# A decoder layer in one launch: expert weights fetched as one block, and value sums handled per batch of eight heads

## The diff under test

Gate, up and down weights of an expert lie in one tile, side by side, and one fetch brings all three (384 KB). The down matmuls read the fetched buffer; TensorE loads no register any more. The fetch into a buffer now waits for the down matmuls of its last user instead of the gate and up matmuls. The sums over values, the copy of them, their transposition and the copy back are one step for both halves of a batch in place of one for each half. The strings of ORDER are new for all engines.

```diff
@@ ORDER, all five strings @@
...
-        guw = sb("guw", [D, E, 2, F])
+        wts = sb("wts", [D, E, 2 * F + FB * D])
+        guw = wts[:, :, 0:2 * F].rearrange("d e (s f) -> d e s f", s=2)
-        dwT = sb("dwT", [128, E, FB, D])
+        dwT = wts[:, :, 2 * F:2 * F + FB * D].rearrange("p e (k d) -> p e k d", k=FB)
...
-        uT = [sb(f"uT{i}", [HG * VW, S]) for i in range(2)]
+        uT = [sb(f"uT{i}", [HG * VW, 2, S]) for i in range(2)]
-        expert_w = [sb(f"expert_w{i}", [D, 2, F]) for i in range(AHEAD)]
+        expert_w = [sb(f"expert_w{i}", [D, 2 * F + FB * D]) for i in range(AHEAD)]
...
-            "u": [((part, k), "TA") for k in range(HALVES) for part in ("u", "uT")],
+            "u": [((part, b), "TA") for b in range(G) for part in ("u", "uT")],
...
@@ SyncE @@
-                        sp.wait_ge(*gu_ps(n - AHEAD))
-                    sp.dma_start(expert_w[n % AHEAD][:], guw[:, bass.ds(e, 1), :, :].rearrange("d a s f -> d (a s) f"))\
+                        sp.wait_ge(*y_ps(n - AHEAD))
+                    sp.dma_start(expert_w[n % AHEAD][:], wts[:, bass.ds(e, 1), :].rearrange("d a w -> d (a w)"))\
...
@@ TensorE, step "u" @@
-                    pe.wait_ge(*cmat_out(i))
-                    for h in range(HG):
-                        ins = pe.matmul(score_bank(i)[h * VW:(h + 1) * VW, 0:S], vaug[p][:, (k // 2) * H + h0 + h, :],
-                                        cmat[i % 2][:, h, :], start=True, stop=True)
-                    ins.then_inc(u_ps.sem, 1)
+                    pe.wait_ge(*cmat_out(i + 1))
+                    for half in range(2):
+                        for h in range(HG):
+                            ins = pe.matmul(score_bank(i)[h * VW:(h + 1) * VW, half * S:(half + 1) * S],
+                                            vaug[p][:, b * H + half * HG + h, :], cmat[half][:, h, :], start=True, stop=True)
+                    ins.then_inc(u_ps.sem, 2)
...
@@ TensorE, step "uT" @@
-                    pe.wait_ge(*uT_out(i))
-                    pe.transpose(score_bank(i)[:, 128:256], uT[i % 2][:], ident[:]).then_inc(uback_ps.sem, 1)
+                    pe.wait_ge(*uT_out(i + 1))
+                    for half in range(2):
+                        ins = pe.transpose(score_bank(i)[:, (2 + half) * S:(3 + half) * S], uT[step[1] % 2][:, half, :], ident[:])
+                    ins.then_inc(uback_ps.sem, 2)
...
@@ TensorE, steps "xT", "gu" and "down" @@
-                    if q == 0:
-                        pe.wait_ge(*routed(u, "owner"))
-                    e = pe.value_load(owner[u % 2][0:1, k:k + 1], min_val=0, max_val=E - 1)
-                    owners[n] = e
-                    e = owners.pop(n)
-                                        dwT[:, bass.ds(e, 1), f, :].rearrange("f a d -> f (a d)"),
+                                        expert_w[n % AHEAD][:, 2 * F + f * D:2 * F + (f + 1) * D],
...
@@ ScalarE @@
-                    act.copy(uT[i % 2][:], score_bank(i)[:, 0:S]).then_inc(uT_out.sem, 1)
+                    act.copy(uT[b % 2][:].rearrange("v k s -> v (k s)"), score_bank(i)[:, 0:2 * S]).then_inc(uT_out.sem, 2)
-                    act.copy(u_sb[p][:, k * HG:(k + 1) * HG, :].rearrange("s h d -> s (h d)"),
-                             score_bank(i)[:, 128:256]).then_inc(u_out.sem, 1)
+                    act.copy(u_sb[p][:, b * H:(b + 1) * H, :].rearrange("s h d -> s (h d)"),
+                             score_bank(i)[:, 2 * S:4 * S]).then_inc(u_out.sem, 2)
```

More of the change, by code:

```diff
@@ L31 @@
 ORDER = {
[L32 to L49, removed]
@@ L50 @@
-    "S": "lcllllbbbblxxlxbbbbxbbybxbbbybbxbbybbbbybbbbbyxxyxbbbbxbbybbxbbybfxbbfbybbxbbybbxbbybbbybxbbxbbybyxb"
-         "bbbxbbybbxbbybbxbfbyfbbbbybfyyfff",
+    "T": "apaaaapppppapappjpppppppppajqajmaaamamujaumqamumumqumauajqaauauaqqmjmamjmuahumqhumuhaqmjhuamuaahuaum"
+         "ajqmqamjumuauqhumqhmahjumuahmqajahuauaqjrmmmmuahuamuqhumqhmuhaamjhaauuaauqjmamamuxmugqjghmauhujmqdhg"
+         "umuadghqxmjhuamuamqdmamuguadqguahudmqghamdghxjmdghdgmauhdgdgxujqrdgdgdgdguaxujqdmgmdgmdamgdagaaxuhgd"
+         "guadmqdaghdumudhqjmuhaumxqjgguhdgjuqdgxmdgdgdmgmdgxumdgudhqgmduhgdmguhqxmdggdhdgmdghxudgdgurdgdgxqdg"
+         "dgduudgxgddggdgdgxdhdgegdgdedexhggedgdgxedgdhdgehdggxedgdedghedgxgedodggedgdgxededgegdgodgxedgdgdedg"
+         "eedoeeeoeeeoeeeoeeeeeoo",
@@ new lines @@
+    "A": "aaaaapappppppppppppajajmaamaaumuammumunmumauajauaunamamjammuhumhumunhamjhuamuaauhunmaamjamumuuhunmhm"
+         "ahumjhuamjaahuunammmamuahuwmuhunmhmuhaamhjaauuaunjamammuxumgghmauhunmjhdumuagdhgxmjhuamunmadmmuguaau"
+         "gdhuamdnghmdghxmdghdgmauhdgdgxudgdgdjgdguxunajwdmgmdgmdamgdagaxuagdhgudamdghdumundhmuhuamxgjgdguhunj"
+         "dgxmdgdgdmgmdgxumdgudhgmdufhgdmgunhxmfdggdhdgmdghxudgdgudgdgxdgdgduwudngxgddggdgdgxdhdgegdgddexhgged"
+         "gdgxedgdhdghdggxedgdedghedgxgdfdggedfgdgxededwgfgdgdgxedgdgdedgedeeeeeeeeeeefff",
@@ new lines @@
+    "V": "pvappppaiaiavjjjqaqvaqqanqqanjqqjnavqnqajnqaqqaqhnhjqjqnhanhqvaqnjqqnanqahqnjhqjhjqhrnrqnaqvnqaqwahn"
+         "qqhaqwhnjqhjanvjaqqnanqaqgghjnqqjnqhhqgghjvnqqanqqnggaqnghaqhganhgghrggrggjqqwjgngjqgqwgngngaaggqqag"
+         "hnqqahnhqqjfgjggnhgfqfgngqnggffgqqgffffhgfqgqhjngghgnghrggrggqqgwgwngggnggnggeggeehggggefghfgefhggff"
+         "gefffghrggeffefggeffgfgfwewgoggoegegggeoeeeoefefofeefefoeefeffoffof",
+    "G": "vcccavkkkjkankkvjknknaknkjvnkknankkkjvwnksnssssanskksvsjknnkaknjkvnknknakwkssssjsnsnsksssksvsanfkkff"
+         "fjknfnffffkfnwsssssnssnsefffffffffffffewfefefefffefffefefff",
@@ L52 @@
+    "S": "lcllllbbbblxxxlbbxbbybbxbbybbxbbybbbbybbbbybbbyxxxbbxbbybbxbbybfbxbfbybbxbbybbxbbybbbbybbbbyxxbbbyxb"
+         "bxbbybbxbbybbxbbfybfbbbyfbbbyyfff",
 }
@@ L943, in ab @@
                 elif step[0] == "u":
-                    k = step[1]
-                    i, h0 = g * HALVES + k, HG * (k % 2)
-                    if k == 0:
+                    b = step[1]
+                    i = g * HALVES + 2 * b
+                    if b == 0:
                         pe.wait_ge(*vc_out(g))
-                    pe.wait_ge(*cmat_out(i))
-                    for h in range(HG):
-                        ins = pe.matmul(score_bank(i)[h * VW:(h + 1) * VW, 0:S], vaug[p][:, (k // 2) * H + h0 + h, :],
-                                        cmat[i % 2][:, h, :], start=True, stop=True)
-                    ins.then_inc(u_ps.sem, 1)
-                elif step[0] == "uT":
-                    i = g * HALVES + step[1]
-                    pe.wait_ge(*uT_out(i))
-                    pe.transpose(score_bank(i)[:, 128:256], uT[i % 2][:], ident[:]).then_inc(uback_ps.sem, 1)
+                    pe.wait_ge(*cmat_out(i + 1))
[4 more added lines that the diff above has]
+                    ins.then_inc(u_ps.sem, 2)
+                elif step[0] == "uT":
+                    i = g * HALVES + 2 * step[1]
+                    pe.wait_ge(*uT_out(i + 1))
+                    for half in range(2):
+                        ins = pe.transpose(score_bank(i)[:, (2 + half) * S:(3 + half) * S], uT[step[1] % 2][:, half, :], ident[:])
+                    ins.then_inc(uback_ps.sem, 2)
                 elif step == "x2T":
@@ L977, in ab @@
                     pe.matmul(psM[:], x2T[:, i, :], aw[:], start=True, stop=True).then_inc(hid_ps.sem, 1)
-            owners = {}
             def c(u, step):
@@ L1023, in c @@
                             ins = pe.matmul(psG[n % 2][:, c0:c0 + S],
-                                            expert_w[n % AHEAD][:, s, f * 128:(f + 1) * 128],
+                                            expert_w[n % AHEAD][:, s * F + f * 128:s * F + (f + 1) * 128],
                                             xsT[j % 2][:, i, :], start=True, stop=True)
@@ L1086, in prep @@
                     act.wait_ge(prep_out, n)
-                    act.activation(dwT[:, 2 * item[1]:2 * item[1] + 2, :, :].rearrange("f e k h -> f (e k h)"),
-                                   ps[:], ACT.Copy, scale=0.5).then_inc(prep_out, 1)
+                    act.activation(wts[:, 2 * item[1]:2 * item[1] + 2, 2 * F:2 * F + FB * D],
+                                   ps[:].rearrange("f (e w) -> f e w", e=2), ACT.Copy, scale=0.5).then_inc(prep_out, 1)
             def ab(g, step):
@@ L1150, in ab @@
                 elif step[0] == "u":
[L1151 to L1155, removed]
-                    act.copy(uT[i % 2][:], score_bank(i)[:, 0:S]).then_inc(uT_out.sem, 1)
+                    b = step[1]
+                    i = g * HALVES + 2 * b
+                    act.wait_ge(*u_ps(i + 1))
+                    if i >= 4:
+                        act.wait_ge(*uback_ps(i - 3))
+                    act.copy(uT[b % 2][:].rearrange("v k s -> v (k s)"), score_bank(i)[:, 0:2 * S]).then_inc(uT_out.sem, 2)
                 elif step[0] == "uT":
[L1158 to L1161, removed]
+                    b = step[1]
+                    i = g * HALVES + 2 * b
+                    act.wait_ge(*uback_ps(i + 1))
+                    if b == 0 and g >= 2:
```

(4 more changed lines are left out.)

## What the kernel has to compute

```python
x = layernorm(x + attn(x, Wq, Wk, Wv))
# cross attention (mLSTM form); q = x, k = v = ctx, heads of 16 features
D = exp(log_D - max_log_D)                     # decay matrix per head, lower triangle
C = (qh @ kh.T / sqrt(dh)) * D
norm = maximum(abs(C.sum(-1)), exp(-max_log_D))
h = (C / (norm + EPS)) @ vh                    # sums over values
x = layernorm(x + headnorm(h) * out_w)
# experts
gate_hidden = einsum('nh,erh->ner', x, W_A)
scores = sqrt(sum(gate_hidden ** 2, -1)); topk_scores, topk_idx = top_k(scores, 2)
g = einsum('ner,efr->nef', gate_hidden, W_B);  up = einsum('nh,efh->nef', x, W_up)
y = einsum('nef,ehf->neh', silu(g) * up, W_down)
x = layernorm(x + einsum('neh,ne->nh', y, w_full))
```

## Baseline

| what | value |
|---|---|
| time, median of 3 runs | 512.73 us (509.2 to 516.14) |
| profiled execution | 512.66 us, span 510.8 us |
| TensorE busy | 411.5 us, 81% |
| VectorE busy | 353.0 us, 69% |
| ScalarE busy | 249.6 us, 49% |
| GpSimd busy | 294.6 us, 58% |
| TensorE busy in 200-250, 250-300, 300-350, 350-400, 400-450 us | 46.36, 42.96, 45.50, 42.00, 41.37 us |
| share of the DMA engines in the same stretches | 0.27, 0.40, 0.40, 0.55, 0.50 |
| chain that ended last | PE 38%, DVE 21%, POOL 18%, issue 13%, ACT 4%, DMA 3% |
| fetch of an expert's weights | x77, 256.0 KB, 2.4 us to landing |
| product with the decay (L1364, VectorE, psB) | x52, 686 ns each |
| ScalarE copy 128x128 (uT, L1156) | 265 ns median |
| ScalarE pass over 128x256 (L1206) | 385 ns mean |

### Its profile

One profiled execution on the slowest core, in us unless ns is written; L12 is line 12 of the kernel. 1 busy time (PEld: TensorE's weight loads), 2 busy tenths in 40 slices (PEclk: granted clock), 3 DMA queues, 4 the chain that ended last, 5 costly groups with the idle time before them and its releaser, 6 DMA issues.

```text
span 510.8 us, 9520 instructions
## 1 busy us (share of the span) xinstructions
PE 411.5 (81%) x2683; PEld 281.9 (55%) x2706; DVE 353.0 (69%) x1076; ACT 249.6 (49%) x664; POOL 294.6 (58%) x319
## 2 busy tenths in 40 slices
PE   6848878789669579999979897999868869898760
PEld 5725444354344345567857565767757657774450
DVE  1743797757977877877938778878735766758830
ACT  2555555655635556656336555574433426533221
POOL 7240672654598774642679688825772776128631
PEclk9998989979979989999989998999998988999975
DMA  8980101001022003123533433444644745411110
GB/s 198 287 227 2 42 0 43 1 1 42 1 94 88 7 21 114 54 83 131 168 118 103 145 100 106 151 134 164 227 166 155 237 155 175 152 42 41 37 41 21
DMA packets 61362, 52.02 MB, mean 102 GB/s; under 512 B 6640, under 2 KB 49152, under 8 KB 61312
## 3 DMA queue, kind: packets, MB, share of 16 engines
q1 hardware_dynamic: 57728, 44.08, 27.2%
q0 software_dynamic: 3584, 7.35, 4.9%
HBM read 16.34 MB, written 14.88 MB: 61 GB/s over the span
## 4 chain that ended last, share of the span: by engine, by line
PE 38%; DVE 21%; POOL 18%; issue 13%; ACT 4%; DMA 3%; POOLq 0%; DVEq 0%; ACTq 0%
POOL xs_d L750 8%; PE psG L1023 6%; POOL hrstd L717 3%; PE psB L941 3%; PE psM L1067 3%; POOL y_rows L767 3%; PE psM L977 3%; PE psT L1039 2%; PE psM L923 2%; DVE cmat L1364 2%; PE psB L1055 2%; PE psB L950 2%; PE psA L1055 2%; DVE res L1396 1%; ACT decay L1148 1%
## 5 line engine op out<-in xcount | busy, mean ns | idle before, releaser
L1023 PE MATMUL psG<-xsT,expert_w 128*128 128x128 f32 x616 | 89.8, 292 | 16.5 <-DVE hidden_rows L1621 10.6
L1023 PEld LDWEIGHTS psG<-xsT,expert_w 128*128 128x128 f32 x616 | 79.6, 201 | 31.7 <-DVE hidden_rows L1621 14.5
L717 POOL TENSOR_TENSOR hrstd<-hvar,minushalf 128x16 f32<-128x16 f32 x16 | 46.7, 2916 | 26.4 <-DVE hvar L1384 26.3
L1206 ACT ACTIVATE hidden_rows<-psG 128x256 f32<-128x256 f32 x77 | 29.5, 385 | 59.4 <-PE psG L1023 58.6
L1039 PE MATMUL psT<-dwT,hidden_rows 128*128 x308 | 50.7, 289 | 4.2 <-DVE hidden_rows L1621 2.1
L1148 ACT ACTIVATE decay<-psM 128x512 f32<-128x512 f32 x64 | 38.4, 600 | 28.6 <-PE psM L923 27.0
L1039 PEld LDWEIGHTS psT<-dwT,hidden_rows 128*128 128x128 f32 x308 | 43.0, 198 | 15.2 <-issue 14.4
L1364 DVE SCALAR_TENSOR_TENSOR cmat<-psB,decay 128x512 f32<-128x512 f32 x52 | 34.6, 686 | 22.7 <-PE psB L941 15.1
L708 POOL TENSOR_TENSOR qmask<-x1T,headmask 128x512 f32<-128x512 f32 x32 | 34.8, 1093 | 26.5 <-PE psB L941 18.8
L1616 DVE SCALAR_TENSOR_TENSOR hidden_rows<-hidden_rows,psG 128x256 f32<-128x256 f32 x77 | 31.7, 412 | 20.8 <-ACT hidden_rows L1206 20.6
L923 PE MATMUL psM<-decay_x,decay_w 128*128 128x512 f32 x64 | 40.2, 628 | 7.2 <-issue 2.3
(11 more groups left out here) (272 smaller groups left out, 937.3 us busy)
## 6 DMA issues: line engine op xcount, KB each, us to landing
expert_w<-guw SPq DMA_DIRECT2D x77, 256.0 KB, 2.4
chunk_rows<-xs_d SPq DMA_DIRECT2D x17, 256.0 KB, 3.1
ys_d<-chunk_rows SPq DMA_DIRECT2D x17, 256.0 KB, 2.6
xs_d<-zeros SPq DMA_DIRECT2D x14, 256.0 KB, 3.8
xin<-in_x SPq DMA_DIRECT2D x8, 256.0 KB, 3.3
cin<-in_ctx SPq DMA_DIRECT2D x8, 256.0 KB, 3.4
out<-y_out SPq DMA_DIRECT2D x8, 256.0 KB, 2.6
chunk_rows<-in_L_ffn_W_down SPq DMA_DIRECT2D x1, 1024.0 KB, 7.5
```

What stands on the lines that cost most here:

```text
L717: pool.tensor_tensor(hrstd[:, heads], hvar[:, heads], minushalf[:, 0:2 * H], ALU.pow)\
L1023: ins = pe.matmul(psG[n % 2][:, c0:c0 + S], expert_w[n % AHEAD][:, s, f * 128:(f + 1) * 128], xsT[j % 2][:, i, :], start=True, stop=True)
```

## Timing with the edit

Run time went down by 3.1%.

The changed kernel took 497.82 us (median; 493.9 to 501.04), the kernel before 512.75 us in the same runs. The ratio is 0.9694, with a 95% interval of 0.9637 to 0.9751. All ratios here are taken without the runs that lay over 1.5% above the fastest of the same kernel, among them four of the ten with only the down weights moved into the fetched block.

What follows compares the result with a forecast made beforehand. TensorE was taken to mostly bound the stages touched, with VectorE and GpSimd also in the chain of waits. From 512.7 us, minus 5, 5 and 1, plus 2, gave about 504 us, range 494 to 515.

Steps and rivals of the forecast that it cites:

- Registers and the fetched block: On TensorE, number loads of 0.306 us and register work of 0.151 us at 77 expert blocks go, mostly hidden: 5 us.
- The larger fetch, with the lost overlap: Fetched block grows by 10 MB; TensorE needs both decay products, VectorE waits to overwrite the first: 2 us charged.
- Merged value steps: TensorE's value sums and transposes save 0.35 us in 32 batches, 5 us counted; ScalarE's 64 copy pairs, 1 us.
- taking half of it as time: On TensorE, of 11 us saved over 32 batches, about half already overlaps with neighbours, leaving 5 us.
- The stall of 0.5 us a batch: VectorE-TensorE overlap lost in 32 batches, larger fetch delaying scatters and gathers: about 524 us; chance 0.14 (slower by over 2%).

## Review

### Why the prediction came out right, and for other reasons

**The outcome.** The forecast was 504 us with a range of 494 to 515, and 497.82 us was measured: the direction and the range hold, the gain is 15 us where 9 was forecast. The account behind it does not hold.

**The main cause.** All engines walk fixed strings of steps, and the change replaced all of them. With the new strings alone, registers and half-by-half value steps kept, the kernel took 0.984 of the time before, about 8 us less. The new strings and the block part (down weights read from the fetched block) took 0.9705; everything together 0.9694. With both parts but the old strings it took 1.0138, about 7 us more than before. So the cause is the new interleaving, together with a block part that pays only in it: in the old strings the block part alone took 1.0062. The forecast did not price the strings at all; that is the step that failed. That 497.82 us lies in its range is luck in part, since the strings, left out of the sum, brought more than the merged steps, counted in it, failed to bring.

**What the strings do.** In the trace of the new strings alone the first expert block starts at 184.2 us against 201.5, and from the start of the last one it takes 48.6 us to the end against 59.8. There the dense layer of the last unit is left over: 44 gate and up matmul passes before, 32 with the new strings. TensorE is busy for 37.5 of those 59.8 us, and for 28.2 of the 48.6 us. This shorter end is 11.2 us, of 12.4 us that the new strings gain in span in the profiled executions, and 9.3 us of it is work of TensorE that was now done earlier. It is read from the traces; no run moved the dense steps alone.

**Registers and the fetched block, counted at 5 us.** The size was near; the reason holds at most in part. With the new strings the block part brings 0.9840 to 0.9705, about 7 us. The forecast put it down to the loads of 0.306 us ahead of each of 77 blocks and the register work behind them. With these loads kept for nothing in the otherwise changed kernel, the ratio was 0.9723. That makes them worth about 1.5 us of the 7, which the intervals can't tell from nothing. The profiled executions put it differently: their spans are 498.4 us with the new strings alone, 497.3 us with the loads kept and 493.8 us for the changed kernel, so that the loads are 3.5 us of 4.6. Either way most of the 23.6 us that 77 loads take hides, as the forecast said. The idle time of the gate and up matmuls that no wait explains was 8.6 us with the register fully in use, 3.4 us with the loads alone, and not listed without them. Behind the rest may stand the register operations ahead of the down matmuls, 154 of 46 ns: without them the weight loads of the down matmuls idle less for issue. The rows are the new strings alone, the loads kept, and the changed kernel:

```profile
L1027 PEld LDWEIGHTS psT<-dwT,hidden_rows 128*128 128x128 f32 x308 | 42.2, 195 | 33.9 <-issue 33.3
```

```profile
L1028 PEld LDWEIGHTS psT<-expert_w,hidden_rows 128*128 128x128 f32 x308 | 43.1, 197 | 34.6 <-DVE hidden_rows L1610 25.2 <-issue 8.5
```

```profile
L1036 PEld LDWEIGHTS psT<-expert_w,hidden_rows 128*128 128x128 f32 x308 | 43.7, 200 | 38.5 <-DVE hidden_rows L1618 27.6 <-issue 9.8
```

That idle time falls from 33.3 to under 10 us with the down weights in the fetched block, loads or not, but waits for VectorE's product take its place, and what of it was worth time no run separates.

**The larger fetch, with the lost overlap counted at 2 us.** The cost was looked for in the wrong place. The larger fetch landed in 2.7 us in place of 2.4. What costs more is when its buffer comes free, after the down matmuls in place of the gate and up matmuls. With that one wait changed in the kernel before, and the fetch at its old size, the kernel took 1.0134 of the time before, 6.9 us more. Counted in TensorE's string, a block's down step stood behind the gate and up step of the second block after it in 56 of 77 cases before, and in 3 of 77 after; it mostly follows that of the next block now. With four buffers that gives the fetch back a block of lead, and TensorE's waits for it (total, times, longest in us) are 14.0 us with the block part in the old strings, 1.0 us in the changed kernel (the row below). That the smaller lag is what did it is an argument from these counts; no run changed the lag alone.

```profile
PE psG L1021 <- DMA expert_w<-wts: 1.0, 1, 1.0
```

SyncE's own string does not do it: put into the old strings with the block part it left 11.5 us of such waits and a ratio of 1.0102.

**Merged value steps, counted at 5 us on TensorE and 1 us on ScalarE.** The durations were right: 16 passes in 0.64 us where 0.67 was estimated, two transposes in the 0.38 us forecast; in the old strings TensorE's busy time fell by 11.3 us. The step that failed is taking half of it as time. With the merged steps alone, in the old strings, the kernel took 1.004 of the time before (0.9998 to 1.0082); with the new strings and the block part, merging moved 0.9705 to 0.9694, less than the intervals can tell. TensorE's waits ahead of the sums did not shrink with the work, 10.2 us in place of 9.9 in the old strings, and its transposes then waited 2.5 us for the copies in place of 0.8. The stall of 0.5 us a batch, the forecast's way to a slower kernel, is not in these waits either.

**The sum.** Terms of 5, 5, 1 and -2 us made 9 us. Measured by the ratios were about 8 us for the strings, 7 us for the block part in them, and nothing that can be told for the merged value steps. The spans of the profiles split the gain otherwise: 510.8 us before, 498.4 us with the new strings alone and 493.8 us with everything, or 12.4 us for the strings and 4.6 us for the rest. Both are gains in either count; their sizes are known to a few us only.

### What to carry to other kernels

Where each engine follows a fixed order, a change that comes with a new order has to be priced as two changes, and a run of the old work in the new order separates them at once. A shorter step of the busiest engine may save nothing while the order makes it wait anyway; in the old order 11.3 us of its work went here for no time that could be told. When a buffer gets one more, later reader, count in the order how far that reader lags: in the old order, with a lag of mostly two blocks, reading from the fetched block lost 0.6% or more, and in the new one, with a lag of mostly one, it won 1.4%.

### What the runs showed of the hardware

TensorE's granted clock falls early in four of the eleven profiled executions and not in the others. In the profile of the kernel before with only the value steps merged it went to 0.50, which is 1.2 GHz, from about 17 to 27 us, and the first expert block started some 5 us late; the kernel before stayed at 1.00, 2.4 GHz, over that time. Windows of 2 us (window, length, busy time and count of PE, PEld, DVE, ACT, POOL, granted clock, DMA share, GB/s), the kernel before and then that one:

```profile
14.00:16.00 2.00, 0.65 (x5) 0.41 (x4) 1.97 (x8) 0.73 (x5) 0.28 (x2) 1.00 0.97 265
18.00:20.00 2.00, 2.00 (x13) 1.52 (x12) 0.28 (x2) 0.68 (x2) 0.00 (x0) 1.00 1.15 319
20.00:22.00 2.00, 2.00 (x13) 1.52 (x12) 1.93 (x11) 1.01 (x2) 0.00 (x0) 1.00 1.12 334
```

```profile
14.00:16.00 2.00, 1.08 (x5) 0.72 (x5) 1.97 (x19) 0.00 (x0) 0.29 (x2) 1.00 0.97 275
18.00:20.00 2.00, 2.00 (x9) 1.75 (x8) 0.00 (x0) 0.58 (x1) 0.00 (x0) 0.50 1.00 285
20.00:22.00 2.00, 2.00 (x6) 1.50 (x6) 1.53 (x6) 0.00 (x0) 0.00 (x0) 0.50 1.15 346
```

From 14 to 16 us TensorE was busy for only 0.65 us in the one and 1.08 us in the other, so that pause alone does not tell them apart. The Trainium skill, "TensorE: Matmul & The Clock Gate", Part 1, says that idling brings the array down to 1.2 GHz; whether this pause brings the fall here no run shows, since the kernel before made it too and kept its clock there. The kernel before with the fetch's one wait changed was busy for the same 0.65 us from 14 to 16 us, and its clock fell to 0.50 all the same, though the two programs differ only in a line that matters once the expert blocks run. In the four executions with the fall the first expert block starts at 206.8 and 206.9 us in the old strings, against 201.1 to 201.5 in the others, and at 189.3 and 189.9 us in the new ones, against 184.2 to 185.4. So single profiles of these kernels are to be compared with 5 us in mind. It fits that the profile of the new strings with the block part, which has the fall, spans 499.1 us and that of the changed kernel, which has none, 493.8 us, while their ratios are 0.9705 and 0.9694.

A copy out of PSUM on ScalarE took 265 ns (median) for 128 columns and 372 ns for 256. Merging two copies so saves 158 ns, and that is also the fixed part of one if the time is linear in the columns. The Trainium skill, "VectorE: DVE Perf Modes", section on the TRN2 errata, has such a copy at 172 cycles plus one for each element, at 1.2 GHz. An estimate from that is 250 and 357 ns, both 15 ns under what the trace has, and 143 ns gained by merging two copies where the trace has 158.
